# A graph-layer kernel: pass 1's normalised x written by GpSimd, and both loops written out

## What was changed

GpSimd writes the normalised x of pass 1 right behind the tile's own power and product, two tiles ahead of its step; ScalarE wrote it one tile ahead. Both write the same buffers under the same wait for `kv_done`. The hardware loops of both walks are replaced by the same steps written out.

```diff
         def walk1(eng, step, edge):
-            for t in range(P1_FIRST):
+            for t in range(P1_BEFORE):
                 step(Tile(t))
-            with eng.Fori(0, P1_A) as i:
+            for e in range(ET):
                 for u in range(RING):
-                    step(Tile(P1_FIRST + u, i))
...
+                    edge(Edges(e), u)
+                    step(Tile(P1_BEFORE + RING * e + u))
+                edge(Edges(e), RING)
+            for t in range(P1_LAST, NT):
                 step(Tile(t))

         def walk2(eng, step):
-            for t in range(-2, P2_FIRST):
-                step(Tile(t))
-            with eng.Fori(0, P2_TURNS) as i:
-                for u in range(RING):
-                    step(Tile(P2_FIRST + u, i))
-            for t in range(P2_FIRST + RING * P2_TURNS, NT + 2):
+            for t in range(-2, NT + 2):
                 step(Tile(t))
...
+            def normal(t):
+
+                wait(pool, kv_done, count_of(t - RING, 1, 1))
+                m = mv[t.slot]
+                pool.tensor_scalar(xn1[t.slot][:, :, 0:P], xin[t.slot][:, :].rearrange("p (c f) -> p c f", c=C),
+                                   m[:, 1:2], m[:, 0:1], ALU.mult, ALU.add).then_inc(xn1_ready, 1)
+
             rstd1(Tile(0))
+            pool.wait_ge(prep_dve, PREP_ALL)
+            normal(Tile(0))
             rstd1(Tile(1))
+            normal(Tile(1))
             pool.wait_ge(job_done, len(JOBS))
 
             def step(t):
                 if (t + 2).within(NT):
                     rstd1(t + 2)
+                    normal(t + 2)
...
-            def normal(t):
-
-                act.wait_ge(rstd1_ready, count_of(t, 2, 2))
-                wait(act, kv_done, count_of(t - RING, 1, 1))
-                m = mv[t.slot]
-                act.activation(xn1[t.slot][:, :, 0:P], xin[t.slot][:, :].rearrange("p (c f) -> p c f", c=C),
-                               ACT.Identity, bias=m[:, 0:1], scale=m[:, 1:2]).then_inc(xn1_ready, 1)
...
             act.wait_ge(prep_dve, PREP_ALL)
-            normal(Tile(0))
             turn(Tile(0))
 
             def step(t):
-                if (t + 1).within(NT):
-                    normal(t + 1)
```

More of the change, by code:

```diff
@@ L98, in gps_layer @@
     P1_A = (NT - P1_FIRST - RING * ET - 4) // RING
-    assert P1_A >= 1 and ET % 2 == 0 and ET >= 6
-    P2_FIRST = 3
-    P2_TURNS = (NTF - 2 - P2_FIRST) // RING
+    assert P1_A >= 1
     agg = nc.dram_tensor("agg_rows", (G_ROWS, D), F32, kind="Internal").ap()
@@ L348, in walk1 @@
         def walk1(eng, step, edge):
-            for t in range(P1_FIRST):
+            for t in range(P1_BEFORE):
                 step(Tile(t))
-            with eng.Fori(0, P1_A) as i:
+            for e in range(ET):
                 for u in range(RING):
-                    step(Tile(P1_FIRST + u, i))
-            first = P1_FIRST + RING * P1_A
-            def period(e, tile):
-                for u in range(RING):
[L361 to L375, removed]
+                    edge(Edges(e), u)
+                    step(Tile(P1_BEFORE + RING * e + u))
+                edge(Edges(e), RING)
+            for t in range(P1_LAST, NT):
                 step(Tile(t))
         def walk2(eng, step):
-            for t in range(-2, P2_FIRST):
-                step(Tile(t))
-            with eng.Fori(0, P2_TURNS) as i:
-                for u in range(RING):
-                    step(Tile(P2_FIRST + u, i))
-            for t in range(P2_FIRST + RING * P2_TURNS, NT + 2):
+            for t in range(-2, NT + 2):
                 step(Tile(t))
```

## What the kernel has to compute

```python
xn = layernorm(x)
# graph part: h = xn @ W.T + b, summed over the edges (and each node itself), weighted by degrees
# mix part: linear attention with 16 heads of 64
k = xn @ Wk; v = xn @ Wv; q = xn @ Wq          # by head
phi_q = elu(q) + 1; phi_k = elu(k) + 1
kv = sum over rows of phi_k.T @ v
ctx = (phi_q @ kv) / (phi_q . sum(phi_k) + 1e-6)
x = x + graph(xn) + ctx @ Wo
x = x + ffn(layernorm(x))                      # a shared expert, and 2 of 8 small experts for each row
```

## Where the time went without the edit

| | |
|---|---|
| median of 3 runs | 2777.2 us (2776.17 to 2778.91) |
| the profiled execution's own time, and its span | 2776.52 us, 2774.8 us |
| mean granted clock of TensorE | 0.985 |
| busy in the span: PE, DVE, ACT, POOL | 95%, 82%, 46%, 14% |
| chain that ended last | PE 82%, DVE 8%, issue 3%, DMA 3%, ACT 2%, POOL 1% |

### One profiled run, no edit

One profiled execution on the slowest core, in us unless ns is written; L12 is line 12 of the kernel. 1 busy time (PEld: TensorE's weight loads), 2 busy tenths in 40 slices (PEclk: granted clock), 3 DMA queues, 4 the chain that ended last, 5 costly groups with the idle time before them and its releaser, 6 DMA issues.

```text
span 2774.8 us, 49611 instructions
## 1 busy us (share of the span) xinstructions
PE 2648.6 (95%) x16454; PEld 1643.6 (59%) x16454; DVE 2272.6 (82%) x5164; ACT 1273.3 (46%) x1821; POOL 382.7 (14%) x595
## 2 busy tenths in 40 slices
PE   5899999869999999999999999999999999999997
PEld 4788888735555555555555555555555555555554
DVE  6678888768888888888888888888888888888884
ACT  1688888644344343434344343434343443434341
POOL 2134333101010101101010101101010101011010
PEclk9899999889999999999999999999999999999998
DMA  9985556445656555565656565555656555555641
GB/s 294 362 290 153 153 157 158 139 92 121 152 122 146 127 142 132 132 143 121 151 117 147 125 146 128 139 136 128 145 120 151 121 145 128 143 131 134 143 95 47
DMA packets 736557, 406.15 MB, mean 146 GB/s; under 512 B 678702, under 2 KB 678702, under 8 KB 736376
## 3 DMA queue, kind: packets, MB, share of 16 engines
q1 hardware_dynamic: 720072, 342.59, 51.0%
q10 hardware_dynamic: 10672, 41.94, 3.8%
q0 software_dynamic: 5760, 20.97, 3.3%
HBM read 146.38 MB, written 93.39 MB: 86 GB/s over the span
## 4 chain that ended last, share of the span: by engine, by line
PE 82%; DVE 8%; issue 3%; DMA 3%; ACT 2%; POOL 1%; DVEq 0%; ACTq 0%; SPq 0%; POOLq 0%
PE ps L955 19%; PE ps L957 19%; PE ps L958 19%; PE ps L964 5%; PE ps L965 5%; PE ps L966 5%; DMA agg_rows<-xn,e_idx 2%; PE ps L876 2%; DVE stats L1119 1%; PE ps L1007 1%; PE ps L892 1%; PE ps L991 1%; ACT mreg L649 1%; DVE mreg L1179 1%; PE ps L993 1%
## 5 line engine op out<-in xcount | busy, mean ns | idle before, releaser
L955 PE MATMUL ps<-w_hi,zreg 128*128 128x512 f16 x1264 | 480.7, 380 | 0.0
L957 PE MATMUL ps<-w_lo,zreg 128*128 128x512 f16 x1264 | 479.5, 379 | 0.0
L958 PE MATMUL ps<-w_hi,zreg 128*128 128x512 f16 x1264 | 479.3, 379 | 0.0
L957 PE MATMUL ps<-mreg,zreg 128*128 128x512 f16 x1264 | 479.1, 379 | 0.0
L958 PE MATMUL ps<-mreg,zreg 128*128 128x512 f16 x1264 | 479.1, 379 | 0.0
L955 PE MATMUL ps<-mreg,zreg 128*128 128x512 f16 x1264 | 479.0, 379 | 0.0
L760 ACT ACTIVATE greg<-greg,sc 128x1024 f16<-128x1024 f32 x79 | 90.7, 1148 | 429.6 <-DVE greg L1407 429.6
L602 POOL TENSOR_TENSOR phi<-phi,z 128x1024 f32<-128x1024 f32 x79 | 151.2, 1915 | 858.9 <-DVE z L1396 858.9
L731 ACT ACTIVATE xn<-zreg,mv 128x1024 f32<-128x1024 f32 x79 | 98.0, 1241 | 363.9 <-POOL mv L598 363.9
L767 ACT ACTIVATE exb<-exb 128x73 f32<-128x73 f32 x79 | 21.0, 265 | 467.4 <-DVE exb L1324 467.4
L955 PEld LDWEIGHTS ps<-w_hi,zreg 128*128 128x128 f16 x1264 | 123.8, 98 | 151.4 <-issue 20.9
(11 more groups left out here) (269 smaller groups left out, 5805.8 us busy)
## 6 DMA issues: line engine op xcount, KB each, us to landing
xreg<-in_x_dram SPq DMA_DIRECT2D x156, 512.0 KB, 3.6
greg<-agg_rows SPq DMA_DIRECT2D x78, 512.0 KB, 4.3
out_dram<-zreg SPq DMA_DIRECT2D x78, 512.0 KB, 3.3
agg_rows<-zreg ACTq DMA_DIRECT2D x10, 2048.0 KB, 14.7
agg_rows<-zreg ACTq DMA_DIRECT2D x16, 1024.0 KB, 5.0
zreg<-in_L_gnn_W_dram SPq DMA_DIRECT2D x1, 4096.0 KB, 15.1
agg_rows<-zreg ACTq DMA_DIRECT2D x1, 4096.0 KB, 13.6
zreg<-in_L_mix_Wo_dram SPq DMA_DIRECT2D x2, 1536.0 KB, 9.4
```

What stands on the lines that cost most here:

```text
L955: pe.matmul(bank(4 + h), lhs[:, c, :], u_hi[:, c, cols], start=(quarter == 0 and c == 0), stop=False)
L957: pe.matmul(bank(4 + h), lhs[:, c, :], u_lo[:, c, cols], start=False, stop=False)
L958: mm = pe.matmul(bank(4 + h), lhs[:, C + c, :], u_hi[:, c, cols], start=False, stop=(quarter == 3 and c == C - 1))
```

## Forecast, written ahead of the run

The prediction took a loop through the scatter into agg_rows to bound pass 1's twenty edge periods. It summed 2777.2 + 35 (writes) - 2 (written-out loops) = 2810 us, with a range of 2790 to 2828.

## Measured

The edit hardly moved the run time (+0.30%).

The changed kernel takes 2786.5 us (median of 20 runs, 2781.27 to 2795.66); before it was 2778.0 us (20 runs, 2776.17 to 2782.18). The ratio is 1.0030, with an interval from 1.0023 to 1.0037: 8.5 us slower.

The account below looks back on a forecast made before the run.

Parts of the forecast that it names:

- the whole length of one write enters each period: Pass 1 edge periods: power and scatter wait for GpSimd's write, most likely 1.75 us; twenty periods make 35 us.
- A loop through the scatter into agg_rows sets the pace: Pass 1, twenty three-tile periods with an edge block: this loop was claimed to set the period, 16.93 us between powers.
- The size of the write: GpSimd's write in pass 1: estimated at 1.2 to 1.9 us, most likely 1.75, from its 128x1024 product of 1915 ns.
- The other writes: Pass 1: a period's two other writes, and the tiles without edges, should just fit behind TensorE's work; no cost counted.
- The size of the written-out loops: Written-out loops save some register work, perhaps 0.1 us a period, 2 us in all.
- In pass 2 they bring nothing: Pass 2: TensorE is busy 500 of 500 us, so nothing is won there.
- The rival given: Loops take over 1.5 us out of each period, a 1.2 us write costs less: 2771 us; faster by over 0.2%: 0.06.
- its relief brings nothing: Pass 1: ScalarE rid of 1.24 us a tile gives nothing back, as it isn't in the loop.

## Afterwards

### Why the prediction was wrong

The change was forecast to cost 33 us, for 2810 us; it cost 8.5 us, for 2786.5 us. The direction was right and the size wrong.

**The main cause of the measured outcome.** Two effects of opposite sign, both in pass 1. Written-out loops alone make the kernel 6.8 us faster (2771.6 us; the kernel before took 2778.4 us beside it). With them in place, GpSimd's write makes it 14.9 us slower (2786.5 us). The write of the first tile of each three-tile edge period stands on GpSimd ahead of the edge block's power and scatter. With only the loops written out, the power came 7.74 us after the index (the instruction that waits for the last scatter), ahead of the end of the key-value matmuls, which lies 8.41 us after the index. With the write, it comes after 9.70 us: GpSimd must first wait for these matmuls (0.67 us more), and then the write with its handing over takes 1.29 us (the write itself 1.20 us). Doubling this write made the stretch 10.87 us long and the kernel another 13.1 us slower, which shows that it lies on the path. Of the 1.96 us by which the stretch grew, 1.26 us came back, since the scatter landed sooner. So the period of pass 1 went from 16.64 us with only the loops written out to 17.34 us; 18 such periods make 12.6 us of the 14.9 us. The rest lies ahead of the first of these periods and behind the last one.

**The step that failed: the scatter's time was taken as a constant, and so "the whole length of one write enters each period".** The forecast lengthened the part from index to power by 1.75 us, took 0.10 us off for the loops, and left the scatter as it was (7.38 us in the period it was read from; 7.85 us on average). Against the kernel before, index to power grew by 1.54 us, from 8.16 to 9.70 us, power to scatter lost 0.07 us, and the scatter's own part fell by 1.09 us, from 7.85 to 6.76 us (6.47 us in the 14 punctual periods of 18). The period grew by 0.39 us, not 1.65 us; 18 such periods make 7.0 us of the 8.5 us. The write releases the next load of x. Before, this load started 0.5 to 1.1 us after the scatter's instruction and shared the DMA engines with its data; now GpSimd finishes the write before it turns to the scatter, and the load is out of the way when the scatter's data starts. That a load in the scatter's way costs about 1.6 us is measured in the old kernel; that this is the whole of the gain in the new one is read from the DMA views, and holding the load back there by 0.7 us did not undo it (2787.7 us, no difference that can be told).

**"A loop through the scatter into agg_rows sets the pace" was half right.** In the kernel before, two loops of almost the same length ran side by side: the one through the scatter, and one that, by the timeline, goes through TensorE's keys, ScalarE's exponentials and VectorE's edge steps. VectorE's idle time in front of the index, released by the scatter, looked like the pace; but with the load of x held behind the scatter, the scatter of the old kernel let the index go 1.57 us sooner (6.28 us for 7.85 us), and the period fell by 0.09 us only. A wait that is real need not be the pace. For the forecast this mattered little, since the loop through the scatter had hardly any slack: one scatter of the kernel before took 8.85 us, and its period grew to 17.88 us. After the change this loop does hold the pace.

**The size of the write.** Estimated at 1.75 us from a product with two tensor inputs (1.92 us); it took 1.20 us, the low end of the range given. The place was right: the write does come ahead of power and scatter and waits for the key-value matmuls. But the forecast put these matmuls' end at the very time of the power, which was so only in the one period it read; in 17 of 18 periods the power started 0.1 to 0.5 us before they ended, and this wait, 0.34 us on average, was left out of the sum. The part from index to power came near the forecast (1.54 us) by luck: a write taken as too long and a wait left out largely cancelled. The other writes do fit behind TensorE's work, as forecast: the tiles without edges keep their 4.45 us, and the key-value matmuls still end 8.41 us after the index, as with only the loops written out.

**The size of the written-out loops.** Forecast at 2 us, measured at 6.8 us, about 0.3 us a period instead of 0.1. They shorten VectorE's chain of short edge steps, where two column reads and the gaps behind them went from 0.27 and 0.29 us to 0.17 and 0.19 us; that this chain is what the period followed is read from the timeline. In pass 2 they bring nothing, as forecast: TensorE is busy 500 of 500 us with and without them. The Trainium skill, Runtime: NRT & Kernel Launch, section Instruction fetch mechanics, says that a taken branch stalls the engine when its target lies outside the instructions already fetched, and gives this as one reason why runtime control flow is expensive. This case agrees that written-out code was faster, by 6.8 us, but the part seen in the trace is register-selected operands in short steps; in pass 2, which was a hardware loop before, TensorE shows no stall.

**The rival given** (written-out loops win more than a short write of 1.2 us costs) had its first condition wrong: it asked for 1.5 us a period and the loops gave 0.3. The write was short, and the kernel still became slower.

**ScalarE.** That its relief brings nothing fits: 89 us of busy time left it, and the end of the key-value matmuls stayed at 8.41 us after the index; no run moved its work away without adding the write elsewhere. Moving the block's first write behind the scatter does not save the change either: 2791.7 us.

**What stays open.** Four of 18 scatters in the changed kernel's profile land 0.8 to 1.9 us late, and since its loop has no slack each delay goes straight into the time: 18 x (6.76 - 6.47) = 5.2 us of that execution. They are not the change's alone: the kernel before has one of 8.85 us, about 1 us late. With the doubled write none is seen. In the DMA views of late turns the engines are almost idle while a few last packets trickle in. Their cause was not found. They may also be why its runs spread over 14 us (2781.27 to 2795.66) where those of before spread over 6 us.

### What to carry to other kernels

Before a wait is called the pace, look at whether it varies while the period does not: here the scatter took 7.38 to 7.95 us in 14 turns of the kernel before and the period stayed between 16.84 and 17.01 us, which speaks for a second loop. When work that has to wait is put ahead of other work, count the wait as well as the work, over many periods and not from one. When work moves to another engine, ask also which transfer its end releases, and against which other transfer that one then runs. And a one-for-one move from an engine with time to spare to another is judged by what stands behind it in the new engine's order, not by the two engines' busy shares.

### What the runs showed of the hardware that was not expected

Some VectorE instructions wait for GpSimd's write. The comparison that writes `same`, 128x128, in the answers by tile (durations in ns, min/median/max), first with only the loops written out, then in the kernel after:

```profile
L1187 DVE TENSOR_SCALAR same<-greg,e_sc x18: 349/351/354, 201.8 to 484.0; 128x128 f32<-128x128 int32 x18
```

```profile
L1187 DVE TENSOR_SCALAR same<-greg,e_sc x18: 874/1124/1132, 203.3 to 498.3; 128x128 f32<-128x128 int32 x18
```

It went from 0.35 to 1.12 us where it falls beside a write; a one-element sum of two SBUF inputs (L67) went from 0.15 to 1.31 us when the write was put beside it. Each ends within 0.15 us of the write beside it (308.82 us for a write that ends at 308.69 us; 316.17 us for one that ends at 316.16 us).

The write took 1.76 us beside the one-element sum instead of 1.20 us, but it is no sign of VectorE: its record begins at 314.40 us, while the scatter's instruction is on GpSimd until 314.91 us, and in the kernel with the doubled write a small GpSimd step that begins behind the scatter in the same way took 1.15 us instead of 0.58 us.

The Trainium skill, SBUF — State Buffer, section Who interferes with whom, says that a VectorE instruction with two SBUF inputs contends with a GpSimd instruction that reads SBUF, and that in a two-port mode one of the two blocks the other for the whole instruction. The trace agrees for the two-input sum: even one element waits for about the length of the write, 1.16 us longer. In which mode the comparison ran no trace shows. In the changed kernel this costs nothing that shows, since VectorE has the operand of the power ready 8.30 us after the index, before the key-value matmuls end at 8.41 us; with the write behind the scatter it is one of the two delays that the period follows.
